# Self-attention by score bank, with other work in the resting bank, and a new order of projections and copies

**Profiler page.** How to read it: one execution, slowest core, us unless ns; L and a number is a source line. 1 busy time by engine, 2 the same in 40 slices (tenths; PEclk the granted TensorE clock), 3 DMA queues, 4 the chain that set the end, 5 groups by cost and what they waited for, 6 DMA issues and landing times. The chain is left out here.

```text
span 1648.0 us, 60095 instructions; the slowest of 8 cores (1629.5 to 1648.0 us)
## 1 busy us (share of the span) xinstructions
PE 1461.6 (89%) x23220; PEld 1152.1 (70%) x23220; DVE 1081.9 (66%) x2632; ACT 1106.1 (67%) x5218; POOL 933.6 (57%) x1399
## 2 busy tenths in 40 slices
PE   5789999999999999999999999998497796997693
PEld 4567777777777777777777777776274484887472
DVE  4567777777777777777777777776453342435455
ACT  3678888888888888888888888887163352333362
POOL 1456777767777677776777767777332132332030
PEclk8999999999999999999999999999698677898796
DMA  7000000000000000000000000001203500000000
GB/s 174 8 6 8 9 6 12 9 9 9 7 11 10 8 9 7 10 9 8 10 7 10 9 8 9 8 7 31 62 1 111 163 1 1 1 1 1 1 1 7
DMA packets 31818, 32.07 MB, mean 19 GB/s; under 512 B 6512, under 2 KB 26928, under 8 KB 31024
## 3 DMA queue, kind: packets, MB, share of 16 engines
q1 hardware_dynamic: 31536, 28.23, 6.4%
HBM read 23.76 MB, written 0.26 MB: 15 GB/s over the span
## 5 line engine op out<-in xcount | busy, mean ns | idle before, releaser
L531 ACT ACTIVATE room<-a_s,a_shift 128x129 f32<-128x129 f32 (+1 forms) x2048 | 666.1, 360 | 25.5 <-DVE a_shift L635 25.4
L488 POOL TENSOR_TENSOR room<-room,a_rden 128x516 f32<-128x516 f32 (+1 forms) x512 | 416.8, 835 | 319.4 <-DVE a_rden L641 319.4
L531 ACT ACTIVATION_READ_ACCUMULATOR room<-a_s,a_shift 128x1 f32 x2048 | 462.4, 226 | 0.0
L634 DVE TENSOR_REDUCE a_shift<-a_s 128x4 f32<-128x516 f32 x256 | 178.1, 696 | 194.7 <-PE a_s L831 179.5
L546 ACT ACTIVATE room<-a_pt 128x512 f32<-128x512 f32 (+1 forms) x257 | 153.1, 596 | 188.9 <-PE a_pt L864 187.5
L831 PE MATMUL a_s<-a_keys_queries 64*64 64x128 f32 (+1 forms) x8192 | 226.5, 249 | 0.0
L498 POOL TENSOR_TENSOR a_oT_l<-room,a_oT_h 128x256 fp32r<-128x256 f32 x256 | 187.3, 732 | 20.5
L831 PEld LDWEIGHTS a_s<-a_keys_queries 64*64 64x64 f32 x8192 | 197.9, 135 | 0.0
L762 PE MATMUL a_work<-a_xT_h,a_wq_h 128*128 128x256 f32 x508 | 170.5, 336 | 9.7 <-DVE a_keys_queries L608 8.3
L608 DVE TENSOR_TENSOR a_keys_queries<-a_work,a_bq 128x512 f32<-128x512 f32 x254 | 172.8, 680 | 8.2 <-PE a_work L762 1.8
L876 PE MATMUL a_po<-room,a_v 128*64 128x256 f32 x1024 | 167.5, 405 | 5.2 <-DVE a_v L621 3.2
(11 more groups left out here) (449 smaller groups left out, 3149.5 us busy)
## 6 DMA issues: line engine op xcount, KB each, us to landing
a_early_v<-a_v SPq DMA_DIRECT2D x64, 64.0 KB, 2.0
a_x<-x SPq DMA_DIRECT2D x16, 128.0 KB, 2.4
w_f_w<-L_ffn_w1T SPq DMA_DIRECT2D x1, 2048.0 KB, 10.1
w_f_w<-L_ffn_w3T SPq DMA_DIRECT2D x1, 2048.0 KB, 16.4
w_g_keys<-L_attn_keys SPq DMA_DIRECT2D x1, 2048.0 KB, 9.8
nx_all<-L_attn_WqT SPq DMA_DIRECT2D x1, 1536.0 KB, 12.1
room<-L_xattn_a_li_w SPq DMA_DIRECT2D x5, 256.0 KB, 6.0
nx_all<-L_attn_WqT SPq DMA_DIRECT2D x2, 256.0 KB, 7.4
```

The lines of the kernel that those rows point to most:

```text
L488: ins = pool.tensor_tensor(tiles, tiles, rden[:, u % 2, seg:seg + 4].rearrange("p (h a) -> p h a", a=1).broadcast_to([128, 4, width]), ALU ...
L531: ins = act.activation(probs[:, u % P_RING, to:to + width], s[:, first:first + width], ACT.Exp, bias=shift[:, par, seg:seg + 1], accum_out ...
L634: dve.tensor_reduce(by_slot(0), score_tiles(u, LATE_SINK, L_W), X_AXIS, ALU.max, negate=True).then_inc(shift_ready, 1)
```

**Old kernel.**

| what | before |
|---|---|
| time, median of 3 | 1648.64 us (1648.23 to 1662.78) |
| profiled execution, its own time | 1649.79 us |
| span of its slowest core (core 2) | 1648.0 us |
| cores | 1629.5 to 1648.0 us |
| PE, DVE, ACT, POOL busy | 89%, 66%, 67%, 57% |
| 600 to 800 us: PE, DVE, ACT, POOL busy | 195.12, 156.63, 164.58, 146.62 us |
| 600 to 800 us: granted TensorE clock | 1.00 |

**Computes.**

```python
q = (x @ Wq.T + bq).reshape(B, S, H, HD).transpose(0, 2, 1, 3)
k = (x @ Wk.T + bk).reshape(B, S, HK, HD).transpose(0, 2, 1, 3)
v = (x @ Wv.T + bv).reshape(B, S, HK, HD).transpose(0, 2, 1, 3)
k, v = jnp.repeat(k, G, axis=1), jnp.repeat(v, G, axis=1)
scores = jnp.einsum('bhqd,bhkd->bhqk', q, k) * scale
scores = jnp.where(allowed[None, None], scores, neg)          # causal
logits = jnp.concatenate([scores, sink], axis=-1)             # one sink per head
probs = jax.nn.softmax(logits, axis=-1)[..., :-1]
o = jnp.einsum('bhqk,bhkd->bhqd', probs, v)
o = o.transpose(0, 2, 1, 3).reshape(B, S, H * HD)
return o @ Wo.T + bo
# and around it
x = _layernorm(x + _L0_attn_ref(x, ...), axis=-1)
```

**Change tried.** The maxima and exponentials are taken by score bank; ScalarE does the first bank's exponentials, then the rounding, then the copy of transposed probabilities, then the second bank's. Other work uses the resting score bank and stands behind the late weighing; the results' projection stands ahead of the queries'. The transposed x is loaded from memory and split by ScalarE and GpSimd, and four scalings of the layer norms go from VectorE to GpSimd. On VectorE the other copy stands behind the copy of the transposed probabilities, and the late remainder and the queries' copy behind it.

```diff
 # steps of the block, other work
-        Y_COPY, Y_BACK, X_STEP, OWN_STEP = 5, 6, 2, 14
-        K_STEPS, V_STEPS = {3: 0, 4: 1}, {8: 0, 10: 1}
+        Y_COPY, Y_BACK, OWN_STEP = 5, 6, 14
+        X_ROUND, X_REST = 0, 2
+        K_STEPS, V_STEPS = {8: 0, 10: 1}, {4: 0, 12: 1}
...
+                    resting[other_work(u)] = p_s[:, 2 * ((u + 1) % 2), :]
...
 # ScalarE
                     if r == 0:
-                        act.wait_ge(shift_ready, 2 * (u + 1))
...
+                    act.wait_ge(shift_ready, 2 * u + r + 1)
...
                 for u in range(N + V_LAG + 1):
+                    if u < N:
+                        exps(u, 0)
+                    if 0 <= u - V_LAG < N:
+                        late_round(u - V_LAG)
                     if any(pt_parts(u)):
                         pt_copy(u)
-                    if 0 <= u - V_LAG < N:
-                        late_round(u - V_LAG)
                     if u < N:
-                        exps(u, 0)
                         exps(u, 1)
+                    if u < N - STEPS and u % STEPS == X_ROUND:
+                        x_round(u // STEPS + 1)
...
 # VectorE
-                    dve.tensor_reduce(by_slot(0), score_tiles(u, LATE_SINK, L_W), X_AXIS, ALU.max, negate=True).then_inc(shift_ready, 1)
-                    dve.tensor_reduce(by_slot(4), score_tiles(u, EARLY_SINK, E_W), X_AXIS, ALU.max, negate=True).then_inc(shift_ready, 1)
+                    dve.tensor_reduce(shift[:, par, at:at + 2], score_tiles(u, r, LATE_SINK, L_W), X_AXIS, ALU.max, negate=True)
+                    dve.tensor_reduce(shift[:, par, 4 + at:4 + at + 2], score_tiles(u, r, EARLY_SINK, E_W), X_AXIS, ALU.max, negate=True).then_inc(shift_ready, 1)
...
-                    if other_work(u):
-                        other_copy(other_work(u))
                     if u < N:
-                        shifts(u)
+                        shifts(u, 0)
+                        shifts(u, 1)
                     if 0 <= u - 1 < N:
                         denoms(u - 1)
                     if any(pt_parts(u)):
                         pt_copy(u)
+                    if other_work(u):
+                        other_copy(other_work(u))
                     if 0 <= u - V_LAG < N:
                         late_rest(u - V_LAG)
+                    if next_q(u):
+                        q_copy(*next_q(u))
...
-                    if next_q(u):
-                        q_copy(*next_q(u))
...
 # TensorE
+                    if u and other_work(u - 1):
+                        wait_freed(pe, other_work(u - 1))
...
-                    if what:
-                        need(pe, late_ready, min(u - V_LAG, N))
-                        {"x": transpose_x, "k": project_k, "v": project_v, "y": transpose_y, "own": take_own}[what[0]](*what[1:])
                     if u < N:
                         score(u)
...
                         weigh_late(u - V_LAG)
+                    if what:
+                        need(pe, ex_ready, min(2 * u, 2 * N))
+                        {"k": project_k, "v": project_v, "y": transpose_y, "own": take_own}[what[0]](*what[1:])
+                    if 0 <= (u - 5) // 2 < PAIRS:
+                        project_o((u - 5) // 2, (0, 1) if u % 2 else (2, 3))
                     if next_q(u):
                         project_q(*next_q(u))
-                    if 0 <= (u - 5) // 2 < PAIRS:
-                        project_o((u - 5) // 2, (0, 1) if u % 2 else (2, 3))
...
 # GpSimd
+                    pool.tensor_tensor(low, raw, high.bitcast(F32), ALU.subtract).then_inc(x_split, 1)
...
+                    if stage == "x1":
+                        norm.pool_scale(pool, blk, INPUT, x_block(blk), res, DM).then_inc(x1_ready, 1)
```

More of the change, by code:

```diff
@@ L145, in pool_rstd, with pool_scale @@
         pool.tensor_tensor(self.rstd[:, n, :, :], self.var_eps[:, n, :, :], every(self.g.minus_half), ALU.pow).then_inc(self.rstd_ready, 1)
-    def dve_scale(self, dve, blk, n, out, src, width):
-        dve.wait_ge(self.rstd_ready, blk * self.per + n + 1)
+    def pool_scale(self, pool, blk, n, out, src, width):
+        pool.wait_ge(self.rstd_ready, blk * self.per + n + 1)
         for k in range(self.seqs):
-            ins = dve.tensor_scalar(cols(out, k, width), cols(src, k, width), self.mv[:, n, k, 0:1], self.rstd[:, n, k, 0:1], ALU.subtract, ALU.mult)
+            ins = pool.tensor_scalar(cols(out, k, width), cols(src, k, width), self.mv[:, n, k, 0:1], self.rstd[:, n, k, 0:1], ALU.subtract, ALU.mult)
         return ins
@@ L208, in self_attention @@
         xT = halves("xT", [128, 2, W2])
+        xT_raw = sb("xT_raw", [128, 2, W2])
         kT = kq[:, 0:HK * W2].rearrange("p (b n) -> p b n", b=2)
@@ L237, in self_attention @@
         other_made, other_free = sem("other_made"), sem("other_free")
-        xT_ready = sem("xT_ready")
+        xT_loaded, x_rounded, x_split = [sem(f"xT_loaded{k}") for k in (0, 1)], sem("x_rounded"), sem("x_split")
         early_loaded = [sem(f"early_loaded{k}") for k in (0, 1)]
@@ L247, in self_attention @@
         nxg_ready, keys_b_ready, con_g_ready, keys_d_ready = (sem(n) for n in ("nxg_ready", "keys_b_ready", "con_g_ready", "keys_d_ready"))
-        Y_COPY, Y_BACK, X_STEP, OWN_STEP = 5, 6, 2, 14
-        K_STEPS, V_STEPS = {3: 0, 4: 1}, {8: 0, 10: 1}
+        Y_COPY, Y_BACK, OWN_STEP = 5, 6, 14
+        X_ROUND, X_REST = 0, 2
+        K_STEPS, V_STEPS = {8: 0, 10: 1}, {4: 0, 12: 1}
         CONTEXT, INPUT, MIDDLE, LAST = range(4)
[L255 to L258, removed]
+        FINISH_DVE = {1: [("stats", 1, CONTEXT)], 7: [("stats", 1, INPUT)], 10: [("stats", 1, MIDDLE)], 15: [("stats", 1, LAST)]}
+        FINISH_POOL = {0: [("nx", 2)], 1: [("nxg", 2), ("rstd", 1, CONTEXT)], 3: [("keys_b", 2), ("con", 1)], 4: [("con_g", 1)], 5: [("keys_d", 1)],
+                       7: [("rstd", 1, INPUT)], 8: [("x1", 1)], 10: [("rstd", 1, MIDDLE)], 11: [("n1", 1)], 12: [("n1g", 1)], 13: [("xc", 1)],
+                       15: [("rstd", 1, LAST)]}
         def finish_of(stages, u):
@@ L276, in other_work @@
             if blk + 1 < NBLK:
-                if i == X_STEP:
-                    return "x", blk + 1
                 if i in K_STEPS:
@@ L287, in self_attention @@
         first_banks = {("k", 0, 0): p_s[:, 0, :], ("k", 0, 1): p_s[:, 1, :], ("q", 0, 0): p_s[:, 2, :], ("q", 0, 1): p_t[:, 0, :],
-                       ("v", 0, 0): p_t[:, 1, :]}
+                       ("v", 0, 0): p_t[:, 1, :], ("v", 0, 1): p_o[:, :]}
+        resting = {}
         def book_all():
             queries = [("q", 0, 0), ("q", 0, 1), ("q", 1, 0)]
-            others = [("x", 0), ("k", 0, 0), ("k", 0, 1), ("v", 0, 0), ("v", 0, 1)]
+            others = [("k", 0, 0), ("k", 0, 1), ("v", 0, 0), ("v", 0, 1)]
             for u in range(N + STEPS):
@@ L304, in bank_of @@
         def bank_of(what):
-            return first_banks.get(what, p_w[:, :] if what[0] == "q" else p_o[:, :])
+            return first_banks[what] if what in first_banks else p_w[:, :] if what[0] == "q" else resting[what]
         def made(what):
@@ L331, in self_attention, with score_tiles @@
         slot = lambda u, r: r if u % 2 else 1 - r
[L333 to L337, removed]
+        def score_tiles(u, r, first, width):
+            one = p_s[:, score_bank(u, r), first[0]:first[0] + width]
+            parts, columns = one.ap
+            return bass.AP(one.tensor, one.offset, (parts, (first[1] - first[0], 2), columns))
         late_of = lambda k, pr: (k * 2 + pr) * L_W
@@ L387, in load_x, with load_xT @@
                                  t["x"][blk * PER:(blk + 1) * PER].rearrange("b s n -> s b n")).then_inc(x_loaded[blk % X_RING], 16)
+                def load_xT(blk):
+                    need(sp, x_split, blk - 1)
+                    sp.dma_start(xT_raw[:, blk % 2, :], t["x_turned"][blk]).then_inc(xT_loaded[blk % 2], 16)
                 def load_wq(k, first, end):
@@ L400, in load_early @@
                     sp.dma_start(early_v[HS:S, n % 2, :].rearrange("p (b n) -> p b n", b=PER), of_heads).then_inc(early_loaded[n % 2], 16)
-                load_x(0)
+                load_xT(0)
                 sp.dma_start(wk_raw, t["L0_attn_WkT"]).then_inc(wk_loaded, 16)
@@ L421, in _ @@
                 load_early(0)
-                for blk in range(1, X_RING):
+                load_xT(1)
+                for blk in range(X_RING):
                     load_x(blk)
@@ L429, in _ @@
                     blk = n // 4 + 1
+                    if n % 4 == 1 and blk + 1 < NBLK:
+                        load_xT(blk + 1)
                     if n % 4 == 0 and X_RING <= blk < NBLK:
@@ L448, in _, with x_rest @@
                 pool.memset(ones[:, :], 1.0).then_inc(ones_ready, 1)
+                def x_rest(blk):
+                    pool.wait_ge(x_rounded, blk + 1)
+                    raw, high, low = xT_raw[:, blk % 2, :], xT[0][:, blk % 2, :], xT[1][:, blk % 2, :]
```

(57 more changed lines are left out.)

**After the run.** Run time went down by 2.7%.

The changed kernel takes 1607.39 us (median of 4) against 1649.03 us, a ratio of 0.9731 with a 95% interval of 0.9685 to 0.9778: about 42 us less. The ratios in this document come from the executions in which neither die ran at a lower granted clock, so they are not quite the quotients of the medians (here 0.9748). The forecast was 1588 us in a range of 1566 to 1632. The profiled execution took 1607.79 us, its slowest core (core 6) 1606.0 us.

A forecast was written before the change was run, and what follows sets the result against it. TensorE was taken as held by a loop through ScalarE: 4.29 us a unit where a free PE needs about 4.02. 0.27 x 240 is 65 us, plus a few for x's transposes, less new waits: 1588 us, range 1566 to 1632.

The forecast's parts named there:

- That TensorE only looked full: Self-attention: TensorE looks full, but a loop through other engines partly sets its pace, 4.29 us a unit.
- Where the loop ran, and that the new order frees it: Scores wait for bank 0's exponentials behind ScalarE's copy; starting them ahead makes the loop 2.9 us, under PE's 4.0.
- TensorE's own work of a unit, 3.78 us: Unit with a keys projection: 4.61 us score to score, projection about 0.83, so the rest of PE's work is 3.78.
- 0.27 us a unit: Units with little other work: time missing between 4.29 us and the about 4.02 a free PE would need.
- Other work, 0.24 us a unit: Average over a block's 16 units, estimated from four projections and three small items: about 0.24 us of PE.
- A little for new waits: Unsized amount taken off the predicted gain for waits that the change would newly create.
- The scalings on GpSimd as a help: Scaling moved to GpSimd helps VectorE's idle time take the added reductions; no separate size given.
- one unit's gain by 240, 65 us: About 240 of the 256 units gain 0.27 us each, 65 us in all.
- Four reductions for two, 0.28 us more of VectorE a unit: VectorE's reductions by bank: four replace two, adding about 0.28 us a unit, which its idle time takes.
- The transposes of x left out: TensorE no longer transposes x, which was to save another few us.
- The results' projection ahead of the queries', to give the copies time: Other work in the resting bank is copied while the results' projection runs, which also gives the queries' copy its time.
- The other work's new bank: Other work in the resting bank is copied while the results' projection runs; no separate size given.

**Why the prediction was right in its cause and too large in its size.**

A unit is the time from one start of the scores to the next; a block is 16 units, and the stage has 16 blocks.

The main cause: before, TensorE was the limit only in five of the 16 units of a block, the four that project keys or values (4.6 us each) and the one with the own rows (4.35). In the other eleven the limit was a loop: scores, transposes, ScalarE's copy of the transposed probabilities, its rounding, its first four exponentials, and then the next scores, 4.13 to 4.23 us a turn. The change takes the first exponentials out from behind the copy, and a unit falls to TensorE's own 3.90 us. With ScalarE's order alone put back in the changed kernel, the ratio to the kernel before is 0.9962 instead of 0.9731: some 38 us, nearly all of the gain.

- **That TensorE only looked full: right.** TensorE was busy 97% of the time and yet could be sped up. Leaving out one of the three products of the results' projection, 0.24 us of a unit, took 13 us from the kernel before and 41 us from the changed one. The Trainium skill says, in "Perfetto Trace Analysis", section "Identifying the Most-Contended Engine", that the busy share of matmuls is no good measure of how near a kernel is to TensorE's peak. This trace agrees: 195.12 of 200 us busy before and 199.04 after, with 3.7% more units in a given time.
- **Where the loop ran, and that the new order frees it: right.** The wait of the scores for ScalarE is gone (17.9 us of idle time in 700 before, 0.0 after). The loop, forecast at 2.9 us, takes about 3.2 (scores at 598.40, exponentials done at 601.6), still less than TensorE's 3.90.
- **TensorE's own work of a unit, 3.78 us: the step that failed in size.** The prediction took a keys projection as 0.83 us, from its first weight load (607.02) to the end of its stream. But that weight load runs under the matmul ahead of it; what a projection adds is six matmuls at about 0.118 us, 0.71 us. The unit of 4.61 us less 0.71 leaves 3.90 us, which is what every unit without other work takes after, but for the one that waits for GpSimd. The error is 0.12 us a unit, or 0.12 x 240 = 29 us. With 3.90 and some 0.23 of other work (an estimate from the units that carry it), only 0.16 us of the 4.29 was lost before. That is 26 us in 700, nearer to the 17.9 us of idle time in the trace than to the 44 that 0.27 us a unit would make.
- **Other work, 0.24 us a unit: about right.** After, the units with other work add 2.8 us for four projections, 0.17 for turning the results and 0.45 for the own rows: 3.4 us a block, 0.21 a unit.
- **"A little for new waits": about right.** The one new wait, for GpSimd's divided probabilities in one unit of a block, costs 0.43 us a block, some 6 us in all.
- **The scalings on GpSimd as a help: wrong.** The largest pair takes 1.59 us there. Put back on VectorE it takes 1.01 us in the same place and delays the maxima; a block took 66.2 us against 66.3, and the ratio was 0.9724. So in the blocks this part of the change helped nothing, and behind the last scores it cost 3 us: three pairs stand there one behind the other, 1.58 us each where VectorE took 0.60, and the next stage's rows came 41.2 us after the last scores where it had been 38.1.
- **The two ends were not in the sum.** It multiplied one unit's gain by 240, 65 us. Measured were 33 us in the 14 middle blocks, and 12 us from the start, the first and the last block, which by themselves brought more than their share; nothing in the prediction says why. Of the 46 us, 4 did not show in the spans: 3 are those scalings, and the last one lies later and stays open.
- **Four reductions for two, 0.28 us more of VectorE a unit: right.** They took 0.26 us more (0.70 and 0.42 us became 0.41 and 0.28, twice).
- **The transposes of x left out, "another few us": not shown by itself.** Before, the unit that had them took 4.23 us like its neighbours. After, two transposes of the same size, of the results, lengthen a unit from 3.90 to 4.07, so some 0.17 x 16 = 3 us, an estimate.
- **The results' projection ahead of the queries', to give the copies time: no gain.** With the two put back in their old order the ratio was 0.9717, and no unit with a projection became longer.
- **The other work's new bank: named only for its copy, and worth more.** The kernel before with nothing but the maxima and exponentials by bank and ScalarE's new order became slower, 1.0086. Units with no other work ran at 3.90 us, but those that meet it at up to 5.24, because the late results' bank, which other work then still shared, comes free later in that order. The two parts make the gain only together. The Trainium skill's rule in "Perfetto Trace Analysis", section "Matmuls", that independent groups should rotate through different PSUM banks, fits this: the wait of the keys projection for the late remainder was 0.37 us in that run and is absent in the changed kernel.

What stays open: which part of the change made the first block faster (88.9 to 82.5 us). With ScalarE's order put back it was 77.4 us, on another chip, so it is not that order, which rather seems to cost time there; the loaded x and the new bank were not tried alone.

**What to carry to other kernels.**

Compare the steps of a loop that carry extra work with those that don't: where the extra work costs less than its own length, the plain steps are held by something else, and their slack is what a reorder can win. Measure an engine's own work per step between starts of the same kind (start of stream to start of stream), never from a weight load that runs under its predecessor. When work goes to an engine that has time, look also at the end of the stage: there it stands in a chain, and a slower engine costs its whole difference. When an in-order engine gets a new order, ask what each operation that now comes later was setting free; here it was a bank that other work shared, and half of the change alone was a loss.

**What the runs showed of the hardware.**

With all eight cores at dense float32-accurate matmuls, TensorE busy some 796 of 800 us, the granted clock of the profiled execution stayed at 1.00 (2.4 GHz) on every core from 200 to 1000 us. It was 1.00 before as well, at 780 us busy, so that the denser stream cost nothing in clock there.

GpSimd needed 1.58 us for two scalings of 128x128 with a mean and a factor per row. VectorE took 0.60 us for the same two behind the last scores, where GpSimd did nothing beside them. In the middle of the stage, with GpSimd at work, it took 1.01 us (0.34 for the first and 0.75 for the second); what makes the second longer is not shown. Of width 64 one scaling took 0.59 us on GpSimd and 0.31 on VectorE, of width 128 0.80 and 0.34: some 3.3 and 0.5 ns for each further column. The Trainium skill, in "GPSIMD Engine Reference", section "4.1 Engine selection", calls GpSimd roughly at line rate for operations with one tensor input. Here it takes 2.6 times as long as VectorE, with two per-row scalars in each operation; what part of that is the scalars, no run here shows.

Splitting two reductions into four by bank costs little: 0.70 and 0.42 us became 0.41 and 0.28 us, twice. From the start of the first to the start of the operation behind them it was 0.94 us before (604.50 to 605.44) and 1.07 us after the split (599.59 to 600.66).
